# Cross-attention with a mixture of experts: the maxima over the scores run three quarters of a batch ahead, not a whole one

## What was changed

The maxima run 12 tiles ahead, not 16. Ahead of the first slot 12 tiles of batch 0 are taken; the last four tiles of a batch's maxima are taken in slots 0 to 3 of that batch itself, and slots 4 to 15 take tiles 0 to 11 of the next one. The last batch has maxima in its slots 0 to 3 too. The jobs `max_b` and `max_a` move from slots 0 and 8 to 4 and 12, `key` from 4 to 5, `out_a0` and `out_a1` from 12 and 13 to 13 and 14. The order of SyncE's transfers isn't touched.

```diff
--- before.py
+++ after.py
@@ -122,16 +122,18 @@
 CLEARED_IN = {B - 2: (0, 1), B - 1: (2, 3, 4, 5, 6, 7)}
 
 JOBS = (
-    (0, "max_b", 0),
     (1, "query_0", 2),
     (3, "query_1", 2),
-    (4, "key", 2),
+    (4, "max_b", 0),
+    (5, "key", 2),
     (6, "out_b0", -1),
     (7, "out_b1", -1),
-    (8, "max_a", 1),
-    (12, "out_a0", 0),
-    (13, "out_a1", 0),
+    (12, "max_a", 1),
+    (13, "out_a0", 0),
+    (14, "out_a1", 0),
 )
+
+AHEAD = 12
 
 LATE_TILE = 8
 FIRST_JOBS = (("key", 0), ("query_0", 0), ("query_1", 0), ("query_0", 1), ("query_1", 1), ("key", 1))
@@ -144,6 +146,17 @@
         if s == slot and 0 <= n + away < B:
             return job, away
     return None, 0
+
+
+def max_at(slot):
+
+    tile = (slot + AHEAD) % (2 * KV)
+    return (0 if slot < 2 * KV - AHEAD else 1), tile // ST, tile % ST
+
+
+def max_number(b, k, st, pair):
+
+    return 2 * (2 * KV * b + ST * k + st - AHEAD) + pair
 
 
 def tiling_behind(slot, n):
@@ -632,8 +645,7 @@
 
             def take_max(b, n, k, st, pairs=(0, 1)):
                 for pair in pairs:
-                    i = 32 * (b - 1) + 4 * k + 2 * st + pair
-                    dve.wait_ge(max_scored, i + 1)
+                    dve.wait_ge(max_scored, max_number(b, k, st, pair) + 1)
                     h = G * (k % HALF) + 2 * pair
                     nc.vector.tensor_reduce(maxes[:, k // HALF, st, h:h + 2], ps_max[:, pair], AX_X, ALU.max).then_inc(max_taken, 1)
 
@@ -645,9 +657,9 @@
             def split_max(b, n, half):
 
                 if n == 0:
-                    dve.wait_ge(first_taken, ST * HALF * (half + 1))
-                else:
-                    dve.wait_ge(max_taken, 32 * (b - 1) + 16 * half + 16)
+                    dve.wait_ge(first_taken, (ST * HALF, AHEAD)[half])
+                if n >= 1 or half == 1:
+                    dve.wait_ge(max_taken, max_number(b, HALF * (half + 1), 0, 0))
                 if half == 1:
                     dve.wait_ge(job_done["max_a"], b + 1)
                 elif n >= 1:
@@ -709,14 +721,13 @@
             key_rest(1, 1)
             for st in range(ST):
                 normalize(2, 2, st)
-            for k in range(KV):
+            for k in range(AHEAD // ST):
                 for st in range(ST):
                     take_first_max(k, st)
                 if k == HALF - 1:
                     split_max(0, 0, 0)
                 if k == HALF:
                     max_to_rows(0, 0, 0)
-            split_max(0, 0, 1)
 
             def bn_stats_2(t):
 
@@ -801,20 +812,19 @@
                 for k in range(KV):
                     for tc in range(ST):
                         slot = 2 * k + tc
-                        if n + 1 < B:
-                            take_max(b + 1, n + 1, k, tc)
-                            job(slot, b, n, False)
-                            job(slot - 1, b, n, True)
-                        else:
-
+                        away, max_k, st = max_at(slot)
+                        if n + away < B:
+                            take_max(b + away, n + away, max_k, st)
+                            if (max_k, st) in ((HALF - 1, ST - 1), (KV - 1, ST - 1)):
+                                split_max(b + away, n + away, max_k // HALF)
+                        job(slot, b, n, False)
+                        if n == B - 1:
                             router_beside(slot)
-                            job(slot - 1, b, n, None)
+                        job(slot - 1, b, n, True)
                         if n == 0:
                             late_statistics(2 * k + tc)
                         if n == B - 2 and 1 <= 2 * k + tc <= STATS_BEFORE:
                             bn_stats_2(2 * k + tc - 1)
-                    if n + 1 < B and k % HALF == HALF - 1:
-                        split_max(b + 1, n + 1, k // HALF)
                 if n == 0:
                     late_step(RSQRT_STEPS).then_inc(late_rstd, 1)
 
@@ -898,9 +908,8 @@
                 if st == 0 and k % HALF == 0 and 0 in pairs:
                     pe.wait_ge(stack_ready[k // HALF], 32 * b + 32)
                 for pair in pairs:
-                    i, ni = 32 * (b - 1) + 4 * k + 2 * st + pair, 32 * (n - 1) + 4 * k + 2 * st + pair
-                    if ni >= 2:
-                        pe.wait_ge(max_taken, i - 1)
+                    if max_number(n, k, st, pair) >= 2:
+                        pe.wait_ge(max_taken, max_number(b, k, st, pair) - 1)
                     for j in range(2):
                         for strip in tiling:
                             last = nc.tensor.matmul(ps_max[strip, pair, j], q_stack[0:ROWS, n % 2, G * k + 2 * pair + j, st * P + strip.start:st * P + strip.stop],
@@ -957,7 +966,7 @@
                     bank_free("key", 0)
                     do_job("max_a", 0, 0)
 
-            pe.wait_ge(first_taken, ST * KV)
+            pe.wait_ge(first_taken, AHEAD)
             bank_free("key", 1)
 
             def router_turn(t):
@@ -1007,16 +1016,17 @@
                         slot = 2 * k + tc
                         before = tiling_behind(slot - 1, n) if slot or n == 0 else tiling_behind(2 * KV - 1, n - 1)
                         score(b, n, k, tc, before)
-                        if n + 1 < B:
-                            score_for_max(b + 1, n + 1, k, tc, (0,), before)
-                        else:
-                            router_beside(2 * k + tc)
+                        away, max_k, st = max_at(slot)
+                        if n + away < B:
+                            score_for_max(b + away, n + away, max_k, st, (0,), before)
+                        if n == B - 1:
+                            router_beside(slot)
                         if k >= 1:
                             weigh(b, n, k - 1, tc)
                         elif n >= 1:
                             weigh(b - 1, n - 1, KV - 1, tc)
-                        if n + 1 < B:
-                            score_for_max(b + 1, n + 1, k, tc, (1,), tiling_behind(slot, n))
+                        if n + away < B:
+                            score_for_max(b + away, n + away, max_k, st, (1,), tiling_behind(slot, n))
                         job(2 * k + tc, b, n)
 
             each_batch(pe, turn)
```

## What the kernel has to compute

```python
# x: (8, 256, 512), ctx_512: (8, 256, 128), float32; 32 query heads, 8 key/value heads, D = 16
def reference(x, ctx, gate_w, w_gate, w_up, w_down, sw_gate, sw_up, sw_down):
    x = x + xattn(layernorm(x), ctx, ctx)
    x = x + moe(layernorm(x), ...)      # 8 routed experts, 2 of them per token, and a shared one
    return x

def xattn(q, k, v):
    qh = q.reshape(B, S, KV, G, D).transpose(0, 2, 3, 1, 4)
    kh = k.reshape(B, S, KV, D).transpose(0, 2, 1, 3)
    vh = v.reshape(B, S, KV, D).transpose(0, 2, 1, 3)
    scores = einsum('bkgsd,bktd->bkgst', qh, kh) / sqrt(D)
    weights = softmax(scores, axis=-1)
    out = einsum('bkgst,bktd->bkgsd', weights, vh)
    return out.transpose(0, 3, 1, 2, 4).reshape(B, S, E)
```

## The kernel as it stood

| what | measured |
|---|---|
| median of three runs | 783.81 us |
| profiled execution, its own time | 781.2 us |
| its span | 779.4 us |
| TensorE (PE) busy | 720.6 us, 92% |
| VectorE (DVE) busy | 460.5 us, 59% |
| ScalarE (ACT) busy | 289.7 us, 37% |
| window 120 to 140 us (batches 2 and 3): PE, DVE, ACT busy | 19.58, 17.13, 14.74 us |
| window 40 to 50 us (front of attention): PE, DVE busy | 7.80, 9.93 us |
| PE waiting for the context of the key job, 60 to 258 us | 1.9 us, once |

### Profiler output for the unedited kernel

The page is one execution under the profiler, slowest core; times in us unless marked ns, Lnnn a source line. Parts: engine busy times, 40 slices in busy tenths (PEclk is TensorE's granted clock), DMA queues, the critical chain, the costliest instruction groups (busy, mean ns, idle before and its releaser), DMA issues.

```text
span 779.4 us, 17729 instructions
## 1 busy us (share of the span) xinstructions
PE 720.6 (92%) x6106; PEld 566.6 (73%) x6107; DVE 460.5 (59%) x948; ACT 289.7 (37%) x488; POOL 353.0 (45%) x410
## 2 busy tenths in 40 slices
PE   1588999999899877899999999999999999999998
PEld 0234455455455445788899999999999999989987
DVE  6989888888799874845432333333333333466545
ACT  1626777677677742212221222222222222222121
POOL 4304546546799532607624565375343600065120
PEclk9999999999999998999999999999999999999999
DMA  8855465555988884504425588488565721166331
GB/s 307 225 110 153 123 151 153 144 126 152 295 205 256 256 250 137 160 12 188 181 95 160 196 255 255 151 247 268 164 192 185 229 81 67 42 180 198 97 122 55
DMA packets 115188, 132.99 MB, mean 171 GB/s; under 512 B 6817, under 2 KB 87201, under 8 KB 115137
## 3 DMA queue, kind: packets, MB, share of 16 engines
q1 hardware_dynamic: 90000, 72.12, 32.0%
q0 software_dynamic: 25136, 60.17, 25.3%
HBM read 82.98 MB, written 49.02 MB: 169 GB/s over the span
## 4 chain that ended last, share of the span: by engine, by line
PE 59%; DVE 2%; ACT 0%; issue 0%
PE ps_c L1776 19%; PE ps_c L1738 15%; PE ps_y L1797 10%; PE ps_y L1759 9%; PE ps_x L1707 3%; PE ps_c L1787 2%; DVE top_w L1225 0%; DVE w_low L1222 0%; DVE xt_low L1552 0%; DVE ps_c L1571 0%; ACT w_high L1496 0%; DVE w_low L1218 0%; DVE w_low L1229 0%; DVE w_high L1577 0%; DVE x_in L1539 0%
## 5 line engine op out<-in xcount | busy, mean ns | idle before, releaser
L638 DVE TENSOR_REDUCE maxes<-ps_max 128x2 f32<-128x512 f32 x224 | 148.3, 684 | 20.6 <-PE ps_max L906 18.7
L562 ACT ACTIVATE probs<-ps_score 128x1024 f32<-128x1024 f32 x128 | 131.0, 1025 | 55.1 <-PE ps_score L919 54.4
L1776 PE MATMUL ps_c<-w_high,x_high 128*128 x312 | 104.0, 333 | 0.0
L1738 PE MATMUL ps_c<-xt_high,shared_high 128*128 128x256 f32 x352 | 101.6, 289 | 1.6 <-DVE xt_low L1552 1.6
L1738 PE MATMUL ps_c<-xt_high,shared_low 128*128 128x256 f32 x352 | 100.8, 286 | 0.0
L1738 PE MATMUL ps_c<-xt_low,shared_high 128*128 128x256 f32 x352 | 100.7, 286 | 0.0
L1776 PE MATMUL ps_c<-w_high,x_low 128*128 x312 | 100.6, 322 | 0.0
L1776 PE MATMUL ps_c<-w_low,x_high 128*128 x312 | 100.2, 321 | 0.0
L1113 POOL TENSOR_TENSOR w_low<-stage,w_high 128x704 fp32r<-128x704 f32 (+2 forms) x64 | 85.9, 1366 | 26.8 <-DMA w_high<-in_L_ffn_w_gate_dram 26.4
L1581 DVE TENSOR_TENSOR hidden<-ps_c,gated 128x352 f32<-128x352 f32 x39 | 20.5, 525 | 127.0 <-ACT gated L1500 127.0
L906 PE MATMUL ps_max<-k_stack,q_stack 96*32 96x256 bf16 (+1 forms) x1096 | 90.8, 278 | 2.4 <-DVE maxes L638 2.3
(11 more groups left out here) (196 smaller groups left out, 1324.2 us busy)
## 6 DMA issues: line engine op xcount, KB each, us to landing
q_stack<-q_scr SPq DMA_DIRECT2D x16, 768.0 KB, 6.0
x_sorted<-zero SPq DMA_DIRECT2D x8, 1280.0 KB, 12.4
x_in<-x_sorted SPq DMA_DIRECT2D x39, 256.0 KB, 3.3
y_sorted<-to_sort SPq DMA_DIRECT2D x39, 256.0 KB, 2.4
q_scr<-q_part SPq DMA_DIRECT2D x8, 768.0 KB, 3.7
stage<-in_L_ffn_w_gate_dram POOLq DMA_DIRECT2D x8, 704.0 KB, 5.0
stage<-in_L_ffn_w_up_dram POOLq DMA_DIRECT2D x8, 704.0 KB, 5.8
w_high<-in_L_ffn_w_gate_dram POOLq DMA_DIRECT2D x8, 704.0 KB, 5.9
```

Of the source, the lines that this page charges most:

```text
L562: nc.scalar.activation(probs[:, k % 2, tc], ps_score[:, tc], ACT.Exp, scale=SCALE).then_inc(exp_done, 1)
L638: nc.vector.tensor_reduce(maxes[:, k // HALF, st, h:h + 2], ps_max[:, pair], AX_X, ALU.max).then_inc(max_taken, 1)
L1738: last = nc.tensor.matmul(bank[:, half * PAIR:(half + 1) * PAIR], w_part[:, col:col + P], x_part[:, e], start=(e == 0 and k == 0), stop=(e ...
L1776: last = nc.tensor.matmul(bank[:, 0:HID], x_part[:, c], w_part(P, cols), start=(c == 0 and k == 0), stop=(c == EC - 1 and k == 2))
```

## Expected

The prediction took TensorE's order of work to bound attention. Stops of 17 us plus 5.5 us in the last batch minus 4.7 us at the front made plus 18 us, about 801 us, between 792 and 812.

## Measured

The kernel now needs 4.8% more time.

The changed kernel takes 821.87 us (median of six runs, 820.09 to 823.42), the kernel before 784.28 us in the same session (781.68 to 785.7). The ratio is 1.0482, with a 95% interval of 1.046 to 1.0503: slower by 37.8 us, worked out as 784.28 x 0.0482. The prediction was 801 us, with a range that ended at 812.

The account below looks back on a forecast made before the run.

Parts of the forecast that it names:

- The stops: Ahead of the key job in six batches: TensorE waits 2.5 to 3.4 us for the late context load, plus 17 us.
- surcharge of 0.3 us for neighbouring jobs: In the batches: query, maxima and key jobs in neighbouring slots may add 0.3 us.
- The front: Ahead of the first slot: four maxima tiles fewer, 1.17 us each on VectorE, minus 4.7 us.
- The last batch: Last batch: four maxima tiles reappear, plus 4 us, and 1 to 2 us more for a wait of slot 8.
- the first term: Last batch, first slots: VectorE has two reductions besides two bn_stats, some 2.5 us in three slots, plus 4 us.
- the second one: Last batch, slot 8: waits for the second half's row of maxima, copied behind the rsqrt chain, 1 to 2 us more.

## Review

### Why the prediction was wrong in size, and right in direction

The measured slowdown of 37.8 us has one main cause, and it is the forecast one: SyncE issues the load of the context behind the send of the second half's maxima, and that send moved to one slot ahead of the key job, the transposes on TensorE that read the context. With the load issued first the kernel took 797.0 us, 26.4 us less. What failed is how that was priced, and one cause was missing altogether.

**The stops.** The prediction took 2.5 to 3.4 us for each of six stops, entered them as 2.8 us, and so had 17 us. Its own figures make 15 to 20 us before the surcharge of 0.3 us for neighbouring jobs; 17 is their lower half. Measured: 13.9 us for six, 2.3 us each, and 1.9 us of such a wait existed before, so 12 us more. The load landed 2.1 us after its issue in the stretch looked at; the 3.0 us that were read from one stretch of the kernel before were too much.

**The step that failed: a stop was priced by its own length.** Each stop also costs TensorE's clock. Behind the stop of batch 2 the granted clock was 0.50, that is 1.2 of 2.4 GHz, for 3.3 us, and the score-to-score time of a slot with an output job was 3.3 us (125.19 to 128.49) where the next took 1.99 (128.49 to 130.48). All six stops were followed by such a stretch, of 3.3 to 10.1 us. When the stops were taken away, the profiled span fell by 24.4 us against 13.9 us of stops. TensorE's busy time for the same 6154 matmuls fell by 15.4 us, which is the clock's share; in return other waits grew by 4.9 us. By the Trainium skill, page "TensorE: Matmul & The Clock Gate", section "What's actually happening", the clock has two states, 1.2 and 2.4 GHz, and the throttled one is the default, which activity releases. The trace agrees on the two states: windows laid at the edges of the stretches show 1.00 or 0.50 to 0.52.

A row for this price stood in the trace of the kernel before. Its steady batches from 60 to 200 us run at 1.00 throughout, but behind its one stop for the context, of 1.95 us, the clock was halved too (timeline, and the window):

```profile
206.34 0.41 PE L874 MATMUL ps_job<-ident,ctx_cur 128*128 128x128 f32 x2 [1.95 <-DMA ctx_cur<-in_ctx_dram]
...
208.32 1.10 PE L919 MATMUL ps_score<-q_stack,k_stack 98*32 98x512 bf16 x8
```

```profile
207.80:211.20 3.40, 3.40 (x40) 0.52 0.72 259
```

Eight such matmuls of a score take 0.62 us at the full clock (at 177.69 us) and 1.10 here. The prediction read the wait and not what followed it.

**The cause that was missing: the loop's code.** The change makes the code ahead of the batch loop 31 instructions shorter on TensorE (four maxima tiles fewer, of eight instructions each, and a wait more; counted in the compiled programs). At the place where the loop then begins, its second round fetches code again: 43 transfers of code instead of 34, and a gap from 143.9 to 151.3 us at the loop's turn, with half the clock behind it. Shifting the code by about 40 instructions, with waits that do nothing, removed the gap and 9.1 us (813.16 us). Putting the loop of the kernel before at the same place within 256 instructions brought the gap (7.1 us), the 43 transfers and 8.8 us to a kernel in which the order of work had not changed (one run); a third place, 160 instructions on, did neither. By the Trainium skill, page "Runtime: NRT & Kernel Launch", section "Instruction fetch mechanics", TensorE's instruction memory holds 2048 instructions and is refilled in blocks of 256, and a taken branch whose target is outside the current window of two pages stalls for the fetch. The trace agrees with the stall and with transfers of 16 KB (0.70 MB in 43). It doesn't agree that such a branch always stalls: the kernel before turned back over the 1396 instructions of its loop, more than five blocks, without a transfer in the second round, and the measurement decides. Which places lose the code is not settled: three places kept it, and one, met with both orders of the work, lost it.

**The front.** The last four maxima tiles ahead of the first slot were forecast to save 4.7 us. With the load issued first and the loop's code shifted, the first slot's score started at 45.71 us, in the kernel before at 50.12: 4.4 us, about right.

**The last batch.** Forecast at 4 us for VectorE's load in slots 0 to 3 and 1 to 2 us for a wait of slot 8 for its row of maxima. In the same kernel the way from the score of slot 0 to that of slot 7 was 14.66 us against 10.13, so 4.5 us more, with waits for VectorE of 0.9, 0.9 and 1.6 us in it: the first term is about right. A wait for a row of maxima did not occur in that batch, so the second one is not there.

**Together.** Issuing the load first took back 26.4 us, shifting the loop's code after that another 5.0 us (9.1 us when it was done alone), and 6.4 us stayed; the three make up the 37.8 us because they are differences between the same four times, which proves nothing about their parts. In the kernel with both edits (790.97 us) the forecast terms for the front and the last batch nearly cancel, -4.4 and +4.5 us. What stays came mostly from a place where the prediction had nothing but 0.3 us for neighbouring jobs: from slot 5 of batch 4 to the start of the last batch 8.4 us were lost, with a stop of 3.7 us for the rest of a query and one of 1.6 us for the maxima, each with half the clock behind it. This was read from one trace, not tried. The open cause there does not touch the main one.

### What to carry to other kernels

When a transfer is moved to a later trigger, ask what stands behind it in the same engine's program order, and who reads that; a swap of two issues was worth 26 us here. A stop of TensorE in a stretch at full clock is to be priced with what follows at half the clock: here 13.9 us of stops were worth 24.4 us of span. Where the profile shows a gap that waits for nothing, right at a loop's turn, count the transfers of instructions against the other kernel, and shift the code by a few idle instructions before blaming the change of order.

### What the hardware showed that was not expected

- Stops of 2.2 to 2.6 us, with TensorE at full clock ahead of them, were followed by half the clock for 3.3 us and, in other batches, for longer (0.50 from 90.7 to 97.4 us). In the kernel before a stop of 1.95 us was enough (0.52 from 207.8 to 211.2 us).
- A loop's code stays on TensorE or is fetched again depending on where it begins: 34 or 43 transfers, and about 7 us of gap at the turn, by 31 instructions of shift.
- Waits on a semaphore that was already reached are not free: with 80 of them ahead the first matmul started at 6.34 us, with 320 at 19.24 us, an estimate of 54 ns for each of the 240 more.
